# A two-layer transformer block on eight cores: later batches' statistics moved into attention 0, paired maxima in attention 1

## The edit

Setup keeps the statistics of batch 0 alone. Slot -1 takes the sums of batches 1 to 3 (DVE), means, squares and deviations (ACT) and centres them (POOL); after its maxima DVE makes the gates' sizes, biases and the inverses. The loads of these batches are issued behind the other small ones. POOL's normalisation of batch 1, the bias of batch 0 and the split of the later weights go to slots 1, 0 and 3.

In attention 1, quad 0's two products a and b (keys 0 to 511 and 512 to 1023) become one product with keys a and one with the keys' difference b - a. ACT takes Relu of the difference, and DVE one pass, the maximum over a + relu(b - a), in place of two reductions. Quads 1 to 3 are as before. The prologue's idle products go from 1 a step to 4 a step in steps -9 to -2 with 8 in front, and 2 a step from -1 to 2. The quad's shift comes before the next quad's maxima in step -1.

```diff
-            for b in range(1, BATCH):
-                sp.dma_start(tokens_of(b), x_view[:, b * BT:(b + 1) * BT, :]).then_inc(loaded_x[b], 16)
             sp.dma_start(chip.w_out[:].rearrange("p a c -> p (a c)"), dram["w_out"]).then_inc(loaded_w_out, 16)
             sp.dma_start(chip.trial_bits[:].rearrange("p r j -> p (r j)"), dram["trial_bits"]).then_inc(loaded_rest, 16)
             sp.dma_start(chip.w_router1[:], dram["L1_ffn_Wr"]).then_inc(loaded_rest, 16)
+            for b in range(1, BATCH):
+                sp.dma_start(tokens_of(b), x_view[:, b * BT:(b + 1) * BT, :]).then_inc(chip.loaded_x[b], 16)
...
-            for b in range(1, BATCH):
-                square(b)
-            for b in range(1, BATCH):
-                deviate(b)
...
-            for b in POOL_BATCHES:
-                pool.wait_ge(mean_ready, b + 1)
-                nc.gpsimd.tensor_tensor(tokens_of(b), tokens_of(b), per_channel(mean, b), ALU.subtract).then_inc(centred_by_pool, 1)
...
             for t in (1, 2):
                 low_weights(t)
-            for b in range(1, BATCH):
-                means(b)
             modulation(1)
-            for n, k in enumerate((GA, GB)):
-                g = mod[:, :, k, :]
-                size, sign = mag[:, 0, n, :, :], mag[:, 1, n, :, :]
-                link(nc.vector.scalar_tensor_tensor(size, g, -1.0, g, ALU.mult, ALU.max))
-                link(nc.vector.tensor_scalar(size, size, 0.25, None, ALU.max))
-                link(nc.vector.tensor_scalar(sign, g, 0.0, 2.0, ALU.is_ge, ALU.mult))
-                link(nc.vector.scalar_tensor_tensor(g, sign, -1.0, size, ALU.add, ALU.mult))
-            variances(1)
-            variances(2)
             dve.wait_ge(wb_done, 1)
-            link(nc.vector.tensor_tensor(bias_total[:], wb_psum[:, 0:1], col(chip, "b_out"), ALU.add))
-            link(nc.vector.tensor_scalar(chip.g_bias[:, 0, :], mod[:, 0, GA, :], bias_total[:, 0:1], None, ALU.mult))
-            link(nc.vector.tensor_scalar(chip.g_bias[:, 1, :], mod[:, 1, GA, :], col(chip, "bv"), None, ALU.mult))
-            at = ROW_AT["bq_rot"][0]
-            dve.wait_ge(loaded_const, 16)
-            link(nc.vector.tensor_scalar(chip.bqk1[:, 2:4], chip.cols[:, at:at + 2], const(chip, "rot_sign"), WS, ALU.mult, ALU.mult))
-            variances(3)
-            for b in range(1, BATCH):
-                inverses(b)
+            link(nc.vector.tensor_tensor(chip.bias_total[:], wb_psum[:, 0:1], col(chip, "b_out"), ALU.add))
...
-WARM_LAST, WARM_EXPERTS, WARM_PROJECT, WARM_CLOSE1 = 14, 14, 16, 14
+WARM_LAST, WARM_EXPERTS, WARM_PROJECT, WARM_CLOSE1 = 14, 14, 20, 14
...
+            def means():
+                for b in range(1, BATCH):
+                    act.wait_ge(summed, b)
+                    nc.scalar.mul(token_mean[:, tiles_of(b)], token_sum[:, tiles_of(b)], 1.0 / CH).then_inc(mean_ready, 1)
+            def squares(b):
+                act.wait_ge(centred, b)
+                spare = probs[PROBS_RING - b][:].rearrange("p c (t n) -> p (c t) n", n=CH)
+                for k in range((b - 1) * OWN_TILES, b * OWN_TILES):
+                    ins = nc.scalar.activation(spare[:, k % OWN_TILES, :], chip.tokens[:, k, :], ACT.Square, accum_out=token_square[:, k:k + 1])
+                ins.then_inc(squared, 1)
+            def deviations():
+                act.wait_ge(squared, BATCH - 1)
+                nc.scalar.activation(token_deviation[:], token_square[:], ACT.Sqrt, bias=chip.eps[:, 0:1], scale=1.0 / CH).then_inc(deviation_ready, 1)
             def slot(i, order, turn):
                 nxt, n_par = i + 1, (i + 1) % 2
+                if i == -1:
+                    means()
                 for x in order:
+                    if i == -1 and x == ("v",):
+                        for b in range(1, BATCH):
+                            squares(b)
+                        deviations()
...
+            def centre(b):
+                here = chip.tokens[:, tiles_of(b), :]
+                pool.wait_ge(mean_ready, b)
+                nc.gpsimd.tensor_tensor(here, here, token_mean[:, tiles_of(b)].unsqueeze(2).broadcast_to([P, OWN_TILES, CH]), ALU.subtract)\
+                    .then_inc(centred, 1)
...
             def slot(i, order, turn):
                 if i == -1:
-                    for k in range(4):
-                        norm(1, k)
-                    pool.wait_ge(chip.xT_loaded, 16)
-                    for k in range(4):
-                        add_bias(0, k)
-                    later_weights()
+                    for b in range(1, BATCH):
+                        centre(b)
+                    gate_weights()
...
+                        if i == 0:
+                            add_bias(0, u // 2 - 1)
+                        elif i == 1:
+                            norm(1, u // 2 - 1)
+                        elif i == 3:
+                            later_weights(u // 2 - 1)
+                        elif i % PAIRS == PAIRS - 2 and batch < BATCH:
...
+            def sums():
+                for b in range(1, BATCH):
+                    dve.wait_ge(chip.loaded_x[b], 16)
+                    nc.vector.tensor_reduce(token_sum[:, tiles_of(b)], chip.tokens[:, tiles_of(b), :], AX_X, ALU.add).then_inc(summed, 1)
+            def gates_and_biases():
+                mod = chip.mod
+                for k in (CA, CB):
+                    link(nc.vector.tensor_scalar(mod[:, 1, k, :], mod[:, 1, k, :], 1.0, None, ALU.add))
+                for n, k in enumerate((GA, GB)):
+                    g = mod[:, :, k, :]
+                    size, sign = mag[:, 0, n, :, :], mag[:, 1, n, :, :]
+                    link(nc.vector.scalar_tensor_tensor(size, g, -1.0, g, ALU.mult, ALU.max))
+                    link(nc.vector.tensor_scalar(size, size, 0.25, None, ALU.max))
+                    link(nc.vector.tensor_scalar(sign, g, 0.0, 2.0, ALU.is_ge, ALU.mult))
+                    link(nc.vector.scalar_tensor_tensor(g, sign, -1.0, size, ALU.add, ALU.mult))
+                link(nc.vector.tensor_scalar(chip.g_bias[:, 0, :], mod[:, 0, GA, :], chip.bias_total[:, 0:1], None, ALU.mult))
+                link(nc.vector.tensor_scalar(chip.g_bias[:, 1, :], mod[:, 1, GA, :], col(chip, "bv"), None, ALU.mult))
+                dve.sem_inc(bias_ready, 1)
+                dve.wait_ge(deviation_ready, 1)
+                nc.vector.reciprocal(chip.token_inverse1[:], token_deviation[:]).then_inc(inverses_ready, 1)
...
+                if i == -1:
+                    sums()
...
+                if i == -1:
+                    gates_and_biases()
...
-KEEP_WARM1 = 1
+WARM_FIRST, WARM_PAIR, WARM_TURN, WARM_STEADY, WARM_UNTIL = 8, 2, 1, 0, 3
...
+APART_BANKS = OTHERS = 3
+PAIRED = [(j, k) for k in range(QUERY_TILES) for j in (2, 0, 3, 1)]
+def maxima_jobs1(g, m):
+    if g:
+        return [("max", g, j, m // OWN_CHUNKS, m % OWN_CHUNKS) for j in (2, 3, 0, 1)]
+    return [x for j, k in PAIRED[2 * m:2 * m + 2] for x in (("apart", j, k), ("max", 0, j, k, 0))]
...
+            if m < QUADS * STEPS1:
+                jobs += maxima_jobs1(*divmod(m, STEPS1))
+            if t % STEPS1 == STEPS1 - LEAD and 0 <= t // STEPS1 + 1 < QUADS:
+                jobs.insert(0 if t < 0 else len(jobs), ("shift", t // STEPS1 + 1))
...
+            def keep_warm(n, out=scores[1][:, 1, :]):
+                for _ in range(n):
+                    pe.matmul(out, q_sel[:, 0:P], chip.q1[0][:, 0:CHUNK], start=True, stop=True)
+            def run_job(x, warm=0):
+                out = banks[jobs.bank[x]]
+                if jobs.before[x] is not None:
+                    taken(pe, jobs.before[x])
+                keep_warm(warm, out)
...
+                elif x[0] == "apart":
+                    _, j, k = x
+                    pe.wait_ge(apart_ready, 1)
+                    ins = pe.matmul(out, xq[0][ROWS1[j], k * P:(k + 1) * P], apart[ROWS1[j], :], start=True, stop=True, tile_position=(32 * j, 0))
...
+                elif half == 0:
+                    pe.wait_ge(other_ready, len(PAIRED))
...
-                maxima_jobs = [x for x in steps[t] if x[0] == "max"]
+                maxima_jobs = [x for x in steps[t] if x[0] in ("apart", "max")]
                 for x in steps[t]:
-                    if x[0] in ("xq", "xk"):
+                    if x[0] in ("xq", "xk") or (x[0] == "shift" and t < 0):
                         run_job(x)
-                if t < 0:
-                    for _ in range(KEEP_WARM1):
-                        pe.matmul(scores[1][:, 1, :], q_sel[:, 0:P], chip.q1[0][:, 0:CHUNK], start=True, stop=True)
+                if t == FIRST_STEP:
+                    keep_warm(WARM_FIRST)
                 if attending(t):
                     score(t, 0)
-                for x in maxima_jobs[0:2]:
-                    run_job(x)
+                warm = WARM_TURN if -1 <= t < WARM_UNTIL else WARM_STEADY if t >= 0 else 0
+                for n, x in enumerate(maxima_jobs[0:2]):
+                    run_job(x, 0 if n else warm)
```

(127 more changed lines are left out.)

120 lines of the change are left out of this document (54 added, 66 removed).

## The computation

```python
h = _layernorm(x) * (1 + ca) + sa            # x: 4 x 1024 x 128, modulation from silu(c) @ wmod
x = x + ga * _L0_attn_ref(h, ...)            # causal, 16 heads of 64
h = _layernorm(x) * (1 + cb) + sb
x = x + gb * _L0_ffn_ref(h, ...)             # 8 experts, gates above the k-th value of a part of the logits of all batches
h = _layernorm(x) * (1 + ca) + sa            # second layer's modulation
x = x + ga * _L1_attn_ref(h, ...)            # rotary, 16 heads of 8, softmax over 1024 keys
h = _layernorm(x) * (1 + cb) + sb
return x + gb * _L1_ffn_ref(h, ...)          # shared expert and top 2 of 8
```

## Baseline

| | before |
|---|---|
| time, median of 2 runs | 1279.1 us (1278.66 to 1279.54) |
| profiled execution, its own time | 1277.41 us |
| its span, slowest core (the 8 cores: 1263.8 to 1275.6) | 1275.6 us |
| PE / DVE / ACT / POOL busy | 93% / 71% / 57% / 67% |

### Profiler output for the unedited kernel

How to read it: one execution, slowest core, us unless ns; L and a number is a source line. 1 busy time by engine, 2 the same in 40 slices (tenths; PEclk the granted TensorE clock), 3 DMA queues, 4 the chain that set the end, 5 groups by cost and what they waited for, 6 DMA issues and landing times. The chain is left out here.

```text
span 1275.6 us, 25194 instructions; the slowest of 8 cores (1263.8 to 1275.6 us)
## 1 busy us (share of the span) xinstructions
PE 1188.5 (93%) x9681; PEld 520.9 (41%) x9681; DVE 900.8 (71%) x2161; ACT 725.7 (57%) x963; POOL 855.1 (67%) x597
## 2 busy tenths in 40 slices
PE   3599999999999999999999999999998897888887
PEld 3244444444444444444444444444443333111243
DVE  6667776777777777777777777777737887778245
ACT  3265555665556565555655545665466753267586
POOL 2467888778788678777667777767445762993066
PEclk9799999999999999999999999999998999589999
DMA  8000000000000000000000000000000002220000
GB/s 244 26 10 10 9 10 18 10 10 10 10 10 18 10 1 2 1 1 2 2 2 1 1 2 1 2 2 1 2 1 1 1 1 99 59 58 9 1 1 9
DMA packets 11371, 21.22 MB, mean 17 GB/s; under 512 B 1116, under 2 KB 5468, under 8 KB 10996
## 3 DMA queue, kind: packets, MB, share of 16 engines
q1 hardware_dynamic: 10212, 19.08, 5.0%
q10 hardware_dynamic: 1040, 0.52, 0.2%
HBM read 19.34 MB, written 0.26 MB: 15 GB/s over the span
## 5 line engine op out<-in xcount | busy, mean ns | idle before, releaser
L1151 POOL TENSOR_TENSOR total<-total,probs 128x1024 f32<-128x1024 f32 (+3 forms) x279 | 457.3, 1639 | 21.0
L1010 ACT ACTIVATE probs<-pair_banks 128x1024 f32<-128x1024 f32 (+3 forms) x352 | 268.5, 794 | 193.2 <-PE pair_banks L876 131.6
L1253 DVE CUSTOM_DVE_ANT_0 masked<-pair_banks,consts_sb 128x256 bf16<-128x256 f32 (+3 forms) x512 | 220.3, 487 | 73.6 <-PE pair_banks L916 73.6
L887 PE MATMUL o<-probs,values 128*64 128x512 f32 (+3 forms) x1408 | 255.5, 488 | 0.0
L1151 POOL TENSOR_TENSOR total<-probs 128x1024 f32<-128x1024 f32 x31 | 73.3, 2364 | 200.4 <-ACT probs L1010 200.4
L1256 DVE TENSOR_REDUCE maxima<-pair_banks 128x2 f32<-128x1024 f32 x128 | 152.7, 1215 | 36.9 <-PE pair_banks L916 36.7
L1687 POOL TENSOR_TENSOR hidden_low<-active,hidden_high 128x512 f16<-128x512 f32 x100 | 116.7, 1174 | 76.9 <-ACT hidden_high L1654 71.5
L887 PEld LDWEIGHTS o<-probs,values 128*64 128x64 f32 x1408 | 82.4, 136 | 112.5 <-issue 111.9
L859 PE MATMUL pair_banks<-q_high,k_high 64*128 64x512 f16 (+3 forms) x768 | 126.9, 327 | 1.0 <-DVEq L1244 1.0
L861 PE MATMUL pair_banks<-q_high,k_low 64*128 64x512 f16 (+3 forms) x768 | 125.2, 323 | 0.0
L863 PE MATMUL pair_banks<-q_low,k_high 64*128 64x512 f16 (+3 forms) x768 | 125.2, 323 | 0.0
(11 more groups left out here) (340 smaller groups left out, 2319.8 us busy)
## 6 DMA issues: line engine op xcount, KB each, us to landing
w_raw<-in_w SPq DMA_DIRECT2D x16, 256.0 KB, 2.7
mlp_raw<-in_up SPq DMA_DIRECT2D x9, 256.0 KB, 2.7
mlp_raw<-in_down SPq DMA_DIRECT2D x9, 256.0 KB, 2.7
xT<-in_xT SPq DMA_DIRECT2D x1, 2048.0 KB, 12.3
w_qkv_raw<-in_w_qkv SPq DMA_DIRECT2D x3, 512.0 KB, 12.4
tokens<-in_L_attn_x SPq DMA_DIRECT2D x3, 512.0 KB, 13.3
rope_sb<-in_rope SPq DMA_DIRECT2D x1, 1536.0 KB, 9.0
wmod<-in_wmod SPq DMA_DIRECT2D x1, 768.0 KB, 9.1
```

What stands on the lines that cost most here:

```text
L887: pe.matmul(o_psum[DH0 * s:DH0 * (s + 1), c, q0 - c * CHUNK:q0 - c * CHUNK + n], v[i % 2][:, j, s, :], probs_of(i, u)[:, s, :], start=(j = ...
L1010: nc.scalar.activation(probs_of(i, u), src[:, :, 0:unit(u)[3]], ACT.Exp, scale=SCALE).then_inc(probs_ready, 1)
L1151: nc.gpsimd.tensor_tensor(acc, so_far, probs_of(i, u), ALU.add).then_inc(added, 1)
L1253: nc.vector.tensor_tensor_reduce(masked[turn.bank][:, s, here], src[:, s, here], const(chip, "mask_strip")[:, CHUNK - n:], 1.0, LOWEST, AL ...
```

## Measured

The edit saved 1.0% of the run time.

| | before | after |
|---|---|---|
| time, median | 1279.3 us | 1265.8 us |
| ratio after to before | | 0.9896, 95% interval 0.9883 to 0.9908 |
| profiled execution, its own time | 1277.4 us | 1265.9 us |
| its span, slowest core (all eight) | 1275.6 us (1263.8 to 1275.6) | 1264.1 us (1255.0 to 1264.1) |

The account below looks back on a forecast made before the run. DVE was taken to bound the end of setup and PE to pace attention 1's prologue. From 1279.3 us before, 13 us from the front and 15 from attention 1, 28 in all, gave 1251 us, range 1244 to 1266.

Parts of the forecast that it names:

- 13 us from setup and attention 0: Front, setup to attention 0: 15.3 us less at setup's end, 2.5 us taken back in slot -1; 13 us gained.
- 15 from attention 1: Attention 1: first exponential about 8 us sooner, and 7 us less if the denser prologue holds the clock; 15 us gained.
- the end of setup, at 24.5 us instead of 39.8: End of setup: DVE alone sets it; without its work on batches 1 to 3 it comes 15.3 us sooner.
- 2.5 us given back in slot -1: Slot -1: three sums of 1.2 us each and about 3 us of gate operations, partly hidden, cost 2.5 us.
- POOL has room in slots 0, 1 and 3: Attention 0, slots 0, 1 and 3: POOL has room there; no separate cost was given.
- Eight products a step are 1.8 us, and the first exponential comes 8 us sooner: Attention 1's prologue: PE sets the pace at 0.22 us a product, 16 us against some 20; first exponential about 8 us sooner.
- If the denser prologue holds the clock, the 23 us from 1107 to 1130 shrink by 7: Attention 1 after its first exponential: at full clock ACT does 7.0 us of exponentials where it did 5.0; 7 us less.
- The other side of the forecast: Attention 1's prologue: clock falls, steps take 3.5 us, prologue some 8 us longer; slot delays eat the front; 1283 us.

## Review

### Why the prediction missed: most of the gain counted for attention 1 is not there

The forecast was 1251 us: 13 us from setup and attention 0, 15 from attention 1. Measured was 1265.8 us, a ratio of 0.9896 (0.9883 to 0.9908). Nearly the whole gain is that of setup, which hands over about 15 us earlier; some 4 of them are given back in attention 0. Attention 1, worth 15 us in the forecast, gave between nothing and 4: its median from the first selector copy (with which it begins) to its last exponential is 116.5 us before and 116.8 after, and with only setup and attention 0 changed the kernel was 2.8 us slower than with the whole change (ratio 0.9918, 0.9900 to 0.9936, intervals that overlap). The main cause: the denser prologue kept TensorE's clock up only where a low clock costs little. The clock fell at the prologue's end instead, and 7 to 22 us of attention steps ran at the low clock, against 5.5 to 19 before, each costing some 0.43 us.

**Setup: right, with a cost put too high.** The forecast let DVE's end set the end of setup, at 24.5 us instead of 39.8, with 2.5 us given back in slot -1. Attention 0 starts at 24.2 to 26.3, against 39.0 to 41.7 before, and the first exponential of slot 0 moved from 65.4 to 50.6 us in the median of the cores: 14.8 us against 12.8. The sums and gate operations, for which 2.5 us were allowed, cost next to nothing: from the start of attention 0 to the first exponential the slowest core took 25.5 us against 25.4.

**"POOL has room in slots 0, 1 and 3": wrong, 4 us.** GpSimd's share of busy time in these slots is 76% to 78%, which looks like room. But GpSimd adds up the exponentials in a chain, and the next slot's sum products wait for its last addition. Four pieces of later weights, 5 us in slot 3, pushed that addition back; TensorE waited 2.6 us in slot 4, on half of the cores the clock dropped for 3.4 us behind it, and slot 4 went from 26.64 to 29.3 to 31.1 us. With the pieces back in slot -1 slot 4 was 26.64 us again on every core, all slots were 4.1 us shorter, and the ratio to before was 0.9874 (0.9858 to 0.9890).

**"Eight products a step are 1.8 us, and the first exponential comes 8 us sooner": mis-sized.** It came 3.6 us sooner, 26.3 instead of 29.9 us after the first selector copy. Only 4 of the 8 us were added up, from 16 us for the eight idle products in front and eight steps against some 20; the rest was put down to the last step, the selector products and the shift without a figure, and did not come. The 16 were 20 us, from 1067 to 1087. A step of two pairs took 2.14 us, and 2.57 with two selector products. Two full idle products start 0.22 us apart, but a full product behind a 32-row one, and a 32-row one behind a full one, started 0.30 and 0.32 us after it, so a pair with its two idle products took 1.07 us instead of 0.88. The Trainium skill, page "TensorE: Matmul & The Clock Gate", section "Wait — 56ns, not 53.3ns?", has 215.7 ns from start to start for 512 columns at the full clock. The projection's idle products before, 16 in 3.62 us of which the last takes 0.38, agree with 0.216 us; the alternating ones do not come down to it, though no wait stands between a 32-row product and the idle one behind it. The idle products are then the pace of the prologue: with one a step instead of four, the first exponential came 23.7 us after the copy, at a clock of 0.5 for most of that, and the time was the same (ratio 0.9902, 0.9879 to 0.9924).

**"If the denser prologue holds the clock, the 23 us from 1107 to 1130 shrink by 7": wrong, and the largest error.** The prologue does hold the clock, from 1066 to about 1089 us. It falls at the turn, at 1088 to 1095 us, for 7 to 24 us. Before, it had fallen at 1076 to 1082 us and stayed low for 30.7 or 44.4, but 25 to 30 us of that lay in the prologue. There VectorE's reductions, 0.61 us each at either clock, ran without a break for the first 20 of 32, so that a slow TensorE cost next to nothing; in the three steps behind them VectorE waited 0.9 us each for TensorE, so the low clock can have cost up to 2.7 us there (an estimate; no run has that prologue at the full clock). Only 5.5 us (four cores) to 19 us lay on attention steps; after the change 7 to 22 us do. First to last exponential went from 84.8 to 90.5 us before to 87.8 to 93.8 after. In both kernels 1 us of low clock there costs some 0.43 us (5.7 us between cores with 5.5 and 18.7; 6.0 between cores with 8.6 and 22.3). The change removed the cheap part of the low stretch and kept the dear one. At that price the changed kernel would still take 1.6 us longer from first to last exponential at equal low clock (an estimate: 84.1 against 82.4 with none). Some 0.3 of it is quad 1's first maxima, which the early shift puts behind the first exponential: with the shift put back behind them the same estimate gives 83.8. The rest may be the idle products kept in the first attention steps; no run took these out.

**Why it falls.** The new order has TensorE idle for 1.82 us before quad 0's shift (the products that carry the maxima into the scores), which looked like the cause. Filled with nine idle products, the clock fell 5 us later on seven of eight cores, while TensorE was recorded as busy for 97% and more, and nothing was gained (ratio 0.9925, 0.9893 to 0.9956). In the 5 us before that fall 14 of the 19 products of 512 columns used 32 of the 128 rows; in the prologue, where the clock stayed, 10 of 19 in as long. With three idle full products instead of one before each pair of maxima there, it stayed at full on six cores between 1085 and 1105 us (two more, at 0.81 since 953 us, are not counted). So the runs point to the mix of products at the turn, most of them on 32 rows; more full products also mean more products in a stretch, and the two were not tested apart. The Trainium skill, page "TensorE: Matmul & The Clock Gate", section "HAM oscillation — how this bites in real kernels", lays a fall of the clock to gaps in which the engine waits. Here a gap brings the fall forward and is not needed for it. Holding the clock by idle products did not pay: 87.3 us from first to last exponential, against 87.8 to 88.0 on cores of the changed kernel whose clock fell once for 10 us. On the one core where it held with a single idle product before each pair (the wait filled), it was 85.4: 5 us less than the slowest core before, not the 7 of the forecast.

**The other side of the forecast** (the clock falls nevertheless and the prologue's steps last 3.5 us each, 1283 us in all) did not come: the clock fell in the prologue's last step, 1 to 3 us before the first exponential, or on one core behind it.

What stays open: why the low stretch lasts 10 us on some cores and 20 or more on others of the same program, which alone moves attention 1 by 4 us. It also blurs what attention 1 gained. With the same attention 1 but the later weights put back, seven of eight cores had the short stretch and the median from first copy to last exponential was 114.2 us, not 116.8, while the kernel with attention 1 as before had 118.1 on that chip. How the gain divides between the paired maxima and the idle products is open too. Putting the shift back behind the next maxima changed copy to last exponential by 0.2 us at most, so it isn't that order.

### What to carry to other kernels

Before counting a low clock as a cost, ask which engine sets the pace while it is low: in a stretch paced by VectorE it is nearly free, and work that fills TensorE there can push the low stretch into one where TensorE counts. Idle products are products: count them at the rate that the surrounding mix allows, and compare a kernel with fewer of them. An engine's idle share is not room for work placed ahead of a chain that another engine waits for; put such work behind the chain's last link, or where the chain has not begun.

### What the runs showed of the hardware

- With TensorE recorded as busy for 97% and more of the time, the granted clock still fell from 2.4 to 1.2 GHz when 14 of 19 products of 512 columns used 32 of 128 rows (1095 us with the wait filled), and stayed on six cores with three full products in front of every pair of maxima.
- A full product of 512 columns and a 32-row product that follow each other start 0.30 to 0.32 us apart at the full clock, in either order, and 0.22 to 0.23 within one kind.
- The same program on different cores had low stretches of 10.2, 20.5 and 23.9 us at the same place, and first to last exponential of 87.8, 91.7 and 93.8 us with them.
- Some cores had a granted clock of 0.81 for 4 to 161 us. Two cores that had it from 953 us on took 30.7 and 30.9 us, against 26.3 on others, for a prologue that idle products pace.
